# A recommender tower's pair products: band-interleaved partitions, one pair transfer and one stack transfer per tile

### Which function is being tuned?

```python
x0 = xk = e                                    # [2048, 39, 16], gathered from 39 tables
for idx, (W, b) in enumerate(params):          # W: [39, fk, 128], fk = 39, 64, 64
    z = jnp.einsum('bhd,bkd,hks->bsd', x0, xk, W) + b[None, :, None]
    z = jax.nn.relu(z)
    if idx != n_layers - 1:
        half = z.shape[1] // 2
        xk = z[:, :half, :]
        direct.append(z[:, half:, :])
    else:
        direct.append(z)
logit = jnp.sum(jnp.concatenate(direct, axis=1), axis=-1)
...
h = jnp.concatenate([z, dense_ctx], axis=1)    # z here is logit
h = jnp.maximum(h @ W_top1 + b_top1, 0.0)
h = jnp.maximum(h @ W_top2 + b_top2, 0.0)
y = h @ W_top3
```

### What was edited?

Field f and band r of layer 0 move from partition 39r + f to partition 3f + r. With that order one access pattern (39 fields, 3 bands, a run of 7 x 512 numbers) covers all 117 partitions of the pairs, and another (39 fields, 3 times the same row) the stack, so a tile takes two transfers instead of six. The last chunk now has all three bands: the third reads one more repeated row of the scratch, and its weights are loaded as zeros. The weights of layer 0 are loaded to every third partition, and their sum is one VectorE instruction instead of two.

```diff
@@ -36,10 +36,9 @@
 DELTAS = FIELDS // 2 + 1
 BANDS = 3
 PAIR_CHUNKS = (DELTAS + BANDS - 1) // BANDS
-BAND_CHUNKS = (PAIR_CHUNKS, PAIR_CHUNKS, DELTAS - 2 * PAIR_CHUNKS)
 PAIR_ROWS = BANDS * FIELDS
-LAST_PAIR_ROWS = (DELTAS - BANDS * (PAIR_CHUNKS - 1)) * FIELDS
-WRAPPED = DELTAS - 1 + FIELDS
+SPARE_BAND = BANDS - 1
+WRAPPED = BANDS * PAIR_CHUNKS - 1 + FIELDS
 GROUP = 2
 SLOTS = 8
 PARTS = 6
@@ -71,9 +70,7 @@
 
 def rows(layer, c):
 
-    if layer == 0:
-        return LAST_PAIR_ROWS if c == PAIR_CHUNKS - 1 else PAIR_ROWS
-    return P
+    return PAIR_ROWS if layer == 0 else P
 
 
 class Group:
@@ -361,13 +358,12 @@
                 return bass.AP(at.tensor, at.offset, dims)
 
             def load_pair(i, q):
-                for r in range(BANDS):
-                    run = BAND_CHUNKS[r] * COLS
-                    band = x0_pair[r * FIELDS:(r + 1) * FIELDS, 0:BAND_CHUNKS[r], :].rearrange("p c n -> p (c n)")
-                    sp.dma_start(band, source(i, r * PAIR_CHUNKS, q, [[COLS, FIELDS], [1, run]]))\
-                        .then_inc(pair_loaded, 16)
-                    sp.dma_start(x0_stack[r * FIELDS:(r + 1) * FIELDS, :],
-                                 source(i, 0, q, [[COLS, FIELDS], [1, COLS]])).then_inc(pair_loaded, 16)
+
+                bands = [[COLS, FIELDS], [PAIR_CHUNKS * COLS, BANDS], [1, PAIR_CHUNKS * COLS]]
+                sp.dma_start(x0_pair[:, :, :].rearrange("p c n -> p (c n)"), source(i, 0, q, bands))\
+                    .then_inc(pair_loaded, 16)
+                sp.dma_start(x0_stack[:, :], source(i, 0, q, [[COLS, FIELDS], [0, BANDS], [1, COLS]]))\
+                    .then_inc(pair_loaded, 16)
 
             def load_bcast(i, q, k):
 
@@ -492,8 +488,9 @@
         @block.scalar
         def _(act):
             for r in range(BANDS):
-                chunks, first = BAND_CHUNKS[r], r * PAIR_CHUNKS
-                part = slice(r * FIELDS, (r + 1) * FIELDS)
+                first = r * PAIR_CHUNKS
+                chunks = min(PAIR_CHUNKS, DELTAS - first)
+                part = slice(r, PAIR_ROWS, BANDS)
 
                 act.dma_start(w0_sum[part, 0:chunks, :],
                               bass.AP(t["w0_k_wrapped"].tensor, first * SIZE,
@@ -502,6 +499,10 @@
                 act.dma_start(w0_swapped[part, 0:chunks, :],
                               bass.AP(t["w0_h_wrapped"].tensor, first * FIELDS * SIZE,
                                       [[(FIELDS + 1) * SIZE, FIELDS], [FIELDS * SIZE, chunks], [1, SIZE]]))\
+                    .then_inc(cin_w_loaded, 16)
+
+            for w in (w0_sum, w0_swapped):
+                act.dma_start(w[SPARE_BAND:PAIR_ROWS:BANDS, PAIR_CHUNKS - 1, :], t["w0_none"])\
                     .then_inc(cin_w_loaded, 16)
             for w, name in ((w1, "w1"), (w2, "w2")):
                 by_field = t[name].rearrange("(f p) s -> p f s", p=HALF)
@@ -527,7 +528,7 @@
                 act.dma_start(bt2[:], t["b_top2"].rearrange("(c p) -> p c", p=P)).then_inc(mlp_w_loaded, 16)
 
             act.wait_ge(w0_summed, 1)
-            act.dma_start(w0_sum[0:FIELDS, 0, :],
+            act.dma_start(w0_sum[0:PAIR_ROWS:BANDS, 0, :],
                           bass.AP(t["w0_h_wrapped"].tensor, 0, [[(FIELDS + 1) * SIZE, FIELDS], [1, SIZE]]))\
                 .then_inc(w0_diag_loaded, 16)
 
@@ -562,7 +563,7 @@
             def stack(tile):
 
 
-                act.wait_ge(pair_loaded, 16 * 2 * BANDS * (tile + 1))
+                act.wait_ge(pair_loaded, 16 * 2 * (tile + 1))
                 nc.scalar.copy(x0_stack_now[:, :], x0_stack[:]).then_inc(stack_ready, 1)
 
             def high_part(i, group):
@@ -689,12 +690,8 @@
 
         @block.vector
         def _(dve):
-            dve.wait_ge(cin_w_loaded, 16 * (2 * BANDS + 2 * (2 * PIECES + 1)))
-            nc.vector.tensor_add(w0_sum[:, 0:PAIR_CHUNKS - 1, :], w0_sum[:, 0:PAIR_CHUNKS - 1, :],
-                                 w0_swapped[:, 0:PAIR_CHUNKS - 1, :])
-            nc.vector.tensor_add(w0_sum[0:LAST_PAIR_ROWS, PAIR_CHUNKS - 1, :],
-                                 w0_sum[0:LAST_PAIR_ROWS, PAIR_CHUNKS - 1, :],
-                                 w0_swapped[0:LAST_PAIR_ROWS, PAIR_CHUNKS - 1, :]).then_inc(w0_summed, 1)
+            dve.wait_ge(cin_w_loaded, 16 * (2 * BANDS + 2 + 2 * (2 * PIECES + 1)))
+            nc.vector.tensor_add(w0_sum, w0_sum, w0_swapped).then_inc(w0_summed, 1)
             dve.wait_ge(w0_diag_loaded, 16)
             dve.wait_ge(w_hi_made, 1)
             for layer in range(3):
@@ -776,7 +773,7 @@
                     last = nc.vector.tensor_reduce(out[:], sums[:, :, :].rearrange("p q b -> p b q"), AX.X, ALU.add)
                 last.then_inc(logits_ready, 1)
 
-            dve.wait_ge(pair_loaded, 16 * 2 * BANDS)
+            dve.wait_ge(pair_loaded, 16 * 2)
             dve.wait_ge(stack_ready, 1)
             make(None, START[0])
 
@@ -787,7 +784,7 @@
                     dve.wait_ge(xk_ready[1], tile + 1)
                     make(i, first_layer, tile)
                     if next_zeroth:
-                        dve.wait_ge(pair_loaded, 16 * 2 * BANDS * (tile + 2))
+                        dve.wait_ge(pair_loaded, 16 * 2 * (tile + 2))
                         dve.wait_ge(stack_ready, tile + 2)
                         make(i, next_zeroth)
                     if q > 0:
@@ -978,6 +975,7 @@
     w0 = np.asarray(inputs["L0_rec_w0"])
     give("w0_k_wrapped", np.concatenate([w0, w0], axis=1).reshape(-1, SIZE))
     give("w0_h_wrapped", np.concatenate([w0, w0], axis=0).reshape(-1, SIZE))
+    give("w0_none", np.zeros((FIELDS, SIZE), dtype=np.float32))
     for l in (1, 2):
         give(f"w{l}", np.asarray(inputs[f"L0_rec_w{l}"]).reshape(-1, SIZE))
     for l in range(3):
```

### What does the profiler show before the change?

How to read it: one execution, slowest core, us unless ns; L and a number is a source line. 1 busy time by engine, 2 the same in 40 slices (tenths; PEclk the granted TensorE clock), 3 DMA queues, 4 the chain that set the end, 5 groups by cost and what they waited for, 6 DMA issues and landing times.

```text
span 2586.9 us, 32534 instructions
## 1 busy us (share of the span) xinstructions
PE 2476.9 (96%) x8896; PEld 1597.8 (62%) x8896; DVE 2244.9 (87%) x2042; ACT 1293.9 (50%) x1504; POOL 2130.7 (82%) x1303
## 2 busy tenths in 40 slices
PE   0599999999999999999999999999999999999998
PEld 0366666666666666666666666666666666666665
DVE  1599989899888989989899888989989899888986
ACT  1255545445455555545545455545545545455543
POOL 6698888888887888889888888988889888886654
PEclk9999999999999999999999999999999999999999
DMA  4757657566666647657566666647656666666631
GB/s 90 174 197 223 185 161 218 150 203 212 160 194 206 187 157 221 191 156 214 153 205 207 171 188 205 197 144 220 202 150 209 164 201 200 186 179 199 213 126 72
DMA packets 122575, 471.44 MB, mean 182 GB/s; under 512 B 26091, under 2 KB 58030, under 8 KB 82291
## 3 DMA queue, kind: packets, MB, share of 16 engines
q1 hardware_dynamic: 93520, 461.35, 58.6%
q0 software_dynamic: 19968, 5.15, 2.3%
q10 hardware_dynamic: 9059, 4.60, 0.7%
HBM read 463.34 MB, written 7.61 MB: 182 GB/s over the span
## 4 chain that ended last, share of the span: by engine, by line
PE 81%; DMA 10%; DVE 2%; POOL 2%; issue 2%; SPq 2%; ACT 1%; DVEq 0%; POOLq 0%; ACTq 0%
PE z_bank L864 31%; PE z_bank L840 15%; PE z_bank L877 15%; PE z_bank L879 14%; DMA x_bcast<-x0t_scratch 8%; PE xk L832 3%; PE side L896 2%; POOL gathered_x L434 2%; DMA x_stack<-x0t_scratch 1%; PE side L904 1%; DVE split_products L728 1%; DVE products L728 1%; ACT product_hi L574 1%; DMA x0t_scratch<-hid 0%; ACT direct L593 0%
## 5 line engine op out<-in xcount | busy, mean ns | idle before, releaser
L442 POOL TENSOR_TENSOR product_lo<-products,product_hi 128x1024 fp32r<-128x1024 f32 (+1 forms) x640 | 1522.6, 2397 | 288.0 <-ACT product_hi L574 276.4
L728 DVE TENSOR_TENSOR products<-xk,x_bcast 128x1024 f32<-128x1024 f32 x1024 | 1210.8, 1211 | 97.2 <-DMA x_bcast<-x0t_scratch 54.1
L574 ACT CAST product_hi<-products 128x1024 fp32r<-128x1024 f32 (+1 forms) x640 | 672.0, 1050 | 868.9 <-DVE products L728 839.5
L864 PE MATMUL z_bank<-products,w_whole 128*128 128x512 f32 (+2 forms) x2176 | 1026.0, 594 | 3.9 <-DVE products L728 3.7
L877 PE MATMUL z_bank<-product_hi,w_hi 128*128 128x512 f32 (+1 forms) x1920 | 853.9, 454 | 31.4 <-ACT product_hi L574 31.1
L840 PE MATMUL z_bank<-product_lo,w_hi 128*128 128x512 f32 (+1 forms) x1920 | 727.8, 460 | 2.2 <-POOL product_lo L442 2.2
L434 POOL DMA_INDIRECT gathered_x<-in_tbl,ids_now x624 | 601.9, 965 | 143.6 <-issue 129.3
L879 PE MATMUL z_bank<-product_hi,w_lo 128*128 128x512 f32 (+1 forms) x1792 | 704.7, 393 | 0.0
L864 PEld LDWEIGHTS z_bank<-products,w_whole 128*128 128x128 f32 (+2 forms) x2176 | 405.8, 189 | 313.8 <-issue 265.6
L840 PEld LDWEIGHTS z_bank<-product_lo,w_hi 128*128 128x128 f32 (+1 forms) x1920 | 355.6, 189 | 227.7 <-issue 129.5
L877 PEld LDWEIGHTS z_bank<-product_hi,w_hi 128*128 128x128 f32 (+1 forms) x1920 | 361.9, 189 | 189.3 <-issue 79.9
(11 more groups left out here) (34 smaller groups left out, 536.8 us busy)
## 6 DMA issues: line engine op xcount, KB each, us to landing
x_bcast<-x0t_scratch SPq DMA_DIRECT2D x256, 1024.0 KB, 9.6
x_pair<-x0t_scratch SPq DMA_DIRECT2D x128, 546.0 KB
x_bcast<-x0t_scratch SPq DMA_DIRECT2D x64, 768.0 KB
x_pair<-x0t_scratch SPq DMA_DIRECT2D x64, 468.0 KB
x_bcast<-x0t_scratch SPq DMA_DIRECT2D x64, 256.0 KB
x_stack<-x0t_scratch SPq DMA_DIRECT2D x192, 78.0 KB
gathered_x<-in_tbl,ids_now POOLq DMA_INDIRECT x624, 7.9
x0t_scratch<-x0t SPq DMA_DIRECT2D x16, 256.0 KB
```

What stands on the lines that cost most here:

```text
L442: nc.gpsimd.tensor_tensor(product_lo[0:r, at, 0:group.n, :], product_of(i, group, group.c, group.n), product_hi[0:r, at, 0:group.n, :].bit ...
L574: nc.scalar.copy(product_hi[0:r, at, 0:group.n, :], product_of(i, group, group.c, group.n))\
L728: last = nc.vector.tensor_tensor(product_of(i, group, c, n), a.unsqueeze(1).broadcast_to([r, n, COLS]), b, ALU.mult)
L864: last = nc.tensor.matmul(z_now, w_whole[0:r, place[which, c], :], product_of(i, group, c, 1)[:, 0, :], start=(c == 0), stop=(ends and lat ...
```

### How long did it take before?

| what | before |
|---|---|
| time, median of 3 runs | 2586.16 us (2585.62 to 2587.59) |
| profiled execution, its own time | 2588.73 us |
| its span in the profile | 2586.9 us |
| PE (TensorE) busy | 2476.9 us, 96% |
| DVE (VectorE) busy | 2244.9 us, 87% |
| POOL (GpSimd) busy | 2130.7 us, 82% |
| ACT (ScalarE) busy | 1293.9 us, 50% |
| DMA moved | 471.44 MB, mean 182 GB/s |
| x_pair loads | 128 of 546.0 KB and 64 of 468.0 KB |
| x_stack loads | 192 of 78.0 KB |

### What happened to the run time?

Change in run time: +0.18%.

| what | before | after |
|---|---|---|
| time, median | 2586.82 us (2584.53 to 2587.99, 19 runs) | 2590.96 us (2587.98 to 2596.16, 19 runs) |
| ratio to before | | 1.0018, 95% interval 1.0011 to 1.0025 |
| span of the profiled execution | 2586.9 us | 2591.8 us |

The change made the kernel slower by 4.1 us, under 0.2%. Behind that small number stand a gain and a loss, each some ten times as large.

What follows compares the result with a forecast made beforehand. TensorE was taken to set the steady pace, DMA to bound only near the start. Gains of 6 us (first stack), 3 us (second wait) and 1 us (other waits), together 10 us, gave 2576 us, range 2567 to 2588.

Steps and rivals of the forecast that it cites:

- The pairs would load faster over 117 partitions: Pair and stack loads: 300 GB/s instead of 177 to 190, so 1.87 MB take about 6 us, not 10 to 12.
- The start would gain 9 us: Before the loop: first stack lands about 6 us earlier; ScalarE's second wait (7.5 us) mostly goes, TensorE using 3 us.
- The loop was held to be bound by TensorE, worth 1 us: Steady state: TensorE busy 996.31 of 1000 us; its other waits for ScalarE, 11.2 us, fall perhaps 1 us through earlier broadcasts.
- Nothing was counted for the instruction that went away: VectorE's program ahead of the loop: no term for the removed instruction; only four of six DMA issues per tile counted removed.
- Two small zero loads early, hidden under the gathers: Early in the kernel: two small zero loads are added, hidden under the gathers, with no time counted for them.
- The way to the slower side: Start: merged transfer runs at 120 GB/s, first stack 4 us later, second 3 us later, 2593 us; slower had chance 0.06.

### Why the change cost 4 us: a gain of about 40 us in the loads, and a loop head that moved out of reach

**The main cause of the measured outcome.** The changed kernel takes 2590.96 us, 4.1 us more than before (2586.82), because VectorE fetches code of its loop anew in every round. The change makes one instruction out of two in VectorE's program ahead of the loop (the loop has 14 rounds of about 155 us, each the work of one block), and this alone moves the loop's head. At each of the 13 returns to the head the first instruction then comes 4.3 us after the branch and the second another 5.0 us after it (medians of the trace; 0.3 and 0.1 us in the kernel before), with five packets of 8192 bytes of instructions per round, and both come 1.9 us after such a packet starts, every time. With one memset of a single column added ahead of the loop, nothing else, the changed kernel took 2544.31 us and the packets were gone. Set against that kernel, a round of the changed one takes 3.8 us more, and TensorE, which waits for VectorE's products, falls 3.6 us behind within the first 20 of the round's 556 weight loads. With two instructions for the sum again it took 2541.1 and 2541.5 us. With the single addition put into the kernel before, and its pair and stack transfers left alone, that kernel went from 2586.74 to 2667.75 us. The loss is thus 47 us in the changed kernel (2590.96 - 2544.31) and 81 us in the old one. There the first instruction comes 6.3 us after the branch, and TensorE's granted clock fell to its lower level behind each return (behind five in the changed kernel); by the rounds' lengths the clock's part is 12 to 19 of the 81 us and some 3 of the 47, an estimate.

What the list of packets adds: after a branch they start when VectorE has begun none, one, about 9, 131 and about 257 of the loop's 267 instructions of the trace (two more that were queued before the branch are taken off). That fits blocks of some 128 instructions with the loop's first instruction alone at the end of one, so that the body reaches over one block more than it did. That the loop then no longer stays in the engine's buffer is inferred from these places, not measured. The Trainium skill, page "Runtime: NRT & Kernel Launch", section "Instruction fetch mechanics", says that a taken branch whose target isn't in the current window of two pages forces a fetch before execution goes on. By that rule the trace agrees in kind: 0.3 us from the branch to the next instruction with the memset added, 4.3 us without. The page's refills of 16 KiB are not what the trace shows on this queue: the packets here are of 8192 bytes and start microseconds apart.

**The pairs would load faster over 117 partitions: right.** The prediction expected 300 GB/s instead of 190; 329 GB/s were seen while the first pairs loaded (225 instead of 177 a little later), and a packet of 14336 bytes of the pairs took 590 ns instead of 1049. Its reason, the spread over the partitions and not the number of transfers, holds: with six transfers of 39 partitions each, but every third partition instead of 39 neighbours, the kernel took 2544.15 us beside 2541.1 and 2541.5 with two, and a packet 652 ns. The Trainium skill, page "SBUF — State Buffer", section "Door 1: The DMA port swizzle (why `[64,N]` ≈ `[32,N]`)", says that the rate follows the number of SBUF's 16 DMA ports that the partitions reach, and that partitions 0 to 63 reach only half of them. By that table the three bands of 39 neighbours reach 8, 11 and 8 and every third partition up to 116 all 16; the packets' ratio of 1.8 (1049 to 590 ns) agrees in direction and size, though a packet's time is not a rate and which port it used isn't in the trace.

**The start would gain 9 us: right in sum, 9.4 us, but otherwise divided.** The prediction gave 6 us to the first stack, which was to land earlier, and 3 us to the second. TensorE entered the loop 15.7 us earlier in the profiled execution (236.7 against 252.4 us). Of that 6.3 us are not the change's: ScalarE's last copy ahead of the pair loads came at 65.6 us before and at 59.3 us after, with a single gather of 6.1 us in the execution before. (The changed kernel with the memset has such a gather too, of 5.8 us, and reaches the end of its first round at 393.3 us, the changed kernel at 389.3 and the kernel before at 407.4.) The wait for the first stack fell from 16.2 to 13.0 us, by 3.1 and not by 6. That for the second fell from 7.5 to 2.3 us, as expected; up to the loop TensorE kept the whole of 15.7 - 6.3 = 9.4 us.

**The loop was held to be bound by TensorE, worth 1 us: the first wrong step.** It rested on TensorE being busy 996.3 of 1000 us. But there were 3601 matmuls in them, and with the new loads and the loop's head in place 3657 in the same time: the busy time for one was 277 ns against 273, so the matmuls' records stretch where fewer pass, and the share does not show it. A round fell from 154.75 to 152.60 us, 28 us over 13 rounds. What held it was VectorE, which waited 49.0 us for the broadcasts between 400 and 2400 us, in 19 waits of up to 5.1 us; they stood in the same queue behind the slow pairs. With the new loads 1.3 us are left. The place fits: each round of the kernel before has one wait of VectorE of 4.1 to 5.1 us, which ends some 115 us behind TensorE's branch, and TensorE, set against the kernel with the memset load by load, loses its 2.2 us right behind it, between 116 and 136 us; elsewhere it keeps level to within 0.6 us. The view was in the trace before, and it was passed over because TensorE's idle time was small.

**Nothing was counted for the instruction that went away: the second wrong step, and the larger.** "Two small zero loads early, hidden under the gathers" was true, but the single addition was not looked at as a change of the program's length. The prediction put this at nothing; it measured 47 us. The way to the slower side that it named, a merged transfer that runs slower, did not come about at all. 2576 us was off by 15 because it missed some 32 us of gain (2576 less the 2544.31 us with the memset), most of it in the loop, and a loss of 47.

The sum of the two profiled executions, with a round taken from one end of TensorE's round to the next: 13 x (154.75 - 152.60) = 28 us gained by the loads in the loop, about 12 us up to the end of the first round (9.4 at the start and the rest in that round), 6 us by the gathers of that execution, 13 x (156.42 - 152.60) = 50 us lost by the fetches, 1.3 us more at the end: 46 gained, 51 lost, the 4.9 us between the two spans.

### What carries over to other kernels?

When an engine's program ahead of a hardware loop changes by even one instruction, look at the packets of the instruction queue and at the first instructions behind the loop's branch before anything else; an added instruction that does nothing can be worth more than the change. A busy share near 100% doesn't say that an engine sets the pace: count its instructions in a fixed stretch, and ask what the engines that feed it wait for. Where two kernels run the same instructions, set their starts against each other one by one: the place where one falls behind points to the cause. A load over a few dozen neighbouring partitions is worth trying spread over all of them, in one transfer or in several: here it gave some 40 us.

### What did the runs show of the hardware that was not expected?

- From the branch back to a loop's head to VectorE's next instruction 0.3 us pass when no packets of instructions come in the round; with five of them 4.3 to 6.3 us pass to the first and 5.0 us more to the second instruction, each of them 1.9 us behind the start of a packet.
- After such a stall TensorE's granted clock fell to the lower of its two levels (1.2 GHz) behind 5 of 13 returns in the changed kernel, for 17 us in all, and behind all 13 in the kernel before with the single addition, for 61 us.
- The moment of such a fetch can be put down to another engine's instruction (75.7 us "PE z_bank", 12 of its 13 waits) or to "issue" (113.3 us, 13 of its 14), with the same cause.
- Packets of 14336 bytes that go to 39 neighbouring partitions take 1.6 to 1.8 times as long as those to 117 partitions or to every third one (1049 against 590 and 652 ns).
